# Attention output computed with queries on partitions, with the softmax denominator as a 17th value column

### What is the reference?

```python
def reference(x, tok_W, tok_b, Wqkv, Wo, bo, w_re, w_im, bias):     # x: 64 x 256 x 256
    h = concat(mean_over_4_frames(x), fourier_position) @ tok_W.T + tok_b   # 64 x 64 x 256
    q, k, v = split(layernorm(h) @ Wqkv)            # 16 heads of 16
    q, k = l2norm(rope(q)), l2norm(rope(k))
    attn = softmax(q @ k.T / sqrt(16))              # per sequence of 64 tokens and head
    h = h + (attn @ v) @ Wo + bo
    return h + real(ifft(fft(layernorm(h)) @ (w_re + i * w_im))) + bias
```

### What does the change do?

The matmuls of attn @ v take the exponentials as the stationary operand (64 keys x 64 queries) and 17 columns of values as the moving one, 16 values and a one, so that query positions come out on partitions and the denominator is a column of the result. The two sequences and the two heads of a pair use four quarters of the array. VectorE takes the reciprocal of the 16 denominators of a row and makes one multiplication; two PE transposes bring the result to the layout that the product with Wo needs, and it is split straight from PSUM, the low part on VectorE instead of GpSimd. The rows of Wo are reordered on the host to match, its scale has no minus sign any more, and the place of the new jobs in the orders is as below. The value copy is one instruction for both sequences. The order of ScalarE is otherwise unchanged, with `attn_high` last, and the denominators' own four matmuls are gone.

```diff
-        bank_av = bank("bank_av")
-        ps_av = bank_av[:, 0:D].rearrange("p (c t) -> p c t", c=C)
-        bank_den = bank("bank_den")
-        ps_den = bank_den[:, 0:D].rearrange("p (c t) -> p c t", c=C)
+        bank_av = bank("bank_av", (P, S, 512))
+        ps_av = bank_av[:, :, 0:H // 2 * (HD + 1)].rearrange("p q (i d) -> p q i d", d=HD + 1)
+        ps_oT = bank_av[:, 0, 0:D].rearrange("p (q n) -> p q n", q=S)
         bank_h = bank("bank_h")
...
         e = sb("e", [P, RING, G, C, A * T])
-        den_ln, den_r0, den_t, den_s = (
-            sb(name, [P, RING, D]) for name in ("den_ln", "den_r0", "den_t", "den_s"))
-        o_f, o_swap = sb("o_f", [P, RING, C, S, T]), sb("o_swap", [P, RING, C, S, T])
+        den_r = sb("den_r", [P, RING, S, H // 2])
+        o_n = sb("o_n", [P, RING, S, H // 2, HD])
         o_hi, o_lo = sb("o_hi", [P, RING, C, P], F32R), sb("o_lo", [P, RING, C, P], F32R)
...
-            def attn_low(n, m):
-                pool.wait_ge(o_hi_ok, n + 1)
-                if m >= RING:
-                    pool.wait_ge(attn_mm, n - RING + 1)
-                nc.gpsimd.tensor_tensor(o_lo[:, m % RING], o_f[:, m % RING].rearrange("p c q t -> p c (q t)"), o_hi[:, m % RING].bitcast(F32),
-                                        ALU.subtract).then_inc(o_lo_ok, 1)
             def residual1(n, m):
...
                 at(1, normalised)
-                at(-1, attn_low)
...
                 exp_of_ln(ss_ln[:, m % RING], ss_rs0[:, m % RING], -0.5, ss_ln_ok, ss_rs0_ok, n)
-            def den_guess_ln(n, m):
-                act.wait_ge(den_mm, n + 1)
-                nc.scalar.activation(den_ln[:, m % RING], bank_den[:, 0:D], ACT.Ln).then_inc(den_ln_ok, 1)
-            def den_guess(n, m):
-                exp_of_ln(den_ln[:, m % RING], den_r0[:, m % RING], -1.0, den_ln_ok, den_r0_ok, n)
...
             def attn_high(n, m):
-                act.wait_ge(o_placed_ok, n + 1)
+                act.wait_ge(oT_mm, n + 1)
                 if m >= RING:
                     act.wait_ge(attn_mm, n - RING + 1)
-                high(o_f[:, m % RING].rearrange("p c q t -> p c (q t)"), o_hi[:, m % RING], o_hi_ok)
+                high(ps_oT.rearrange("p q (b t) -> p b q t", b=2),
+                     o_hi[:, m % RING].rearrange("p b (q t) -> p b q t", q=S), o_hi_ok)
...
                     act.wait_ge(av_mm, n - RING + 1)
-                for q in range(S):
-                    rows = slice(q * T, (q + 1) * T)
-                    last = nc.scalar.activation(v_seq[rows, m % RING, :, q, :],
-                                                ps_v[rows].rearrange("p (h d) -> p h d", d=HD), ACT.Copy)
-                last.then_inc(v_ok, 1)
+                nc.scalar.activation(v_one[:, m % RING, :, 0:HD], ps_v.rearrange("p (h d) -> p h d", d=HD),
+                                     ACT.Copy).then_inc(v_ok, 1)
...
                 at(3, o_weight_high)
-                at(0, den_guess_ln)
-                at(0, den_guess)
                 at(3, h_guess_ln)
...
-            def den_newton_a(n, m):
-                dve.wait_ge(den_r0_ok, n + 1)
-                nc.vector.tensor_tensor(den_t[:, m % RING], bank_den[:, 0:D], den_r0[:, m % RING], ALU.mult).then_inc(den_t_ok, 1)
-            def den_newton_b(n, m):
-                dve.wait_ge(den_t_ok, n + 1)
-                nc.vector.scalar_tensor_tensor(den_s[:, m % RING], den_t[:, m % RING], 2.0, den_r0[:, m % RING],
-                                               ALU.subtract, ALU.mult).then_inc(den_s_ok, 1)
+            def den_inverse(n, m):
+                dve.wait_ge(av_mm, n + 1)
+                nc.vector.reciprocal(den_r[:, m % RING], ps_av[:, :, :, HD]).then_inc(den_r_ok, 1)
             def attn_normalised(n, m):
-                dve.wait_ge(den_s_ok, n + 1)
-                dve.wait_ge(av_mm, n + 1)
-                if m >= RING:
-                    dve.wait_ge(o_lo_ok, n - RING + 1)
-                nc.vector.tensor_tensor(o_f[:, m % RING].rearrange("p c q t -> p (c q t)"), bank_av[:, 0:D],
-                                        den_s[:, m % RING], ALU.mult).then_inc(o_f_ok, 1)
-            def attn_swapped(n, m):
-                wait_apart(dve, o_f_ok, n, pos_ok)
-                nc.vector.stream_shuffle(o_swap[:, m % RING], o_f[:, m % RING],
-                                         [(p + HD) % (2 * HD) for p in range(2 * HD)]).then_inc(o_swap_ok, 1)
-            def attn_placed(n, m):
-                wait_apart(dve, o_swap_ok, n, pos_ok)
-                for q in range(S):
-                    last = nc.vector.copy_predicated(o_f[:, m % RING, :, q, :],
-                                                     swap_mask[:, q:q + 1].unsqueeze(2).to_broadcast([P, C, T]),
-                                                     o_swap[:, m % RING, :, 1 - q, :])
-                last.then_inc(o_placed_ok, 1)
+                wait_apart(dve, den_r_ok, n, pos_ok)
+                if m >= RING:
+                    dve.wait_ge(oT_mm, n - RING + 1)
+                nc.vector.tensor_tensor(
+                    o_n[:, m % RING], ps_av[:, :, :, 0:HD],
+                    den_r[:, m % RING].unsqueeze(3).to_broadcast([P, S, H // 2, HD]), ALU.mult).then_inc(o_n_ok, 1)
+            def attn_low(n, m):
+                dve.wait_ge(o_hi_ok, n + 1)
+                if m >= RING:
+                    dve.wait_ge(attn_mm, n - RING + 1)
+                nc.vector.tensor_tensor(
+                    o_lo[:, m % RING].rearrange("p b (q t) -> p b q t", q=S),
+                    ps_oT.rearrange("p q (b t) -> p b q t", b=2),
+                    o_hi[:, m % RING].bitcast(F32).rearrange("p b (q t) -> p b q t", q=S),
+                    ALU.subtract).then_inc(o_lo_ok, 1)
...
                 at(3, h_moments)
-                at(0, den_newton_a)
                 at(-1, attn_added)
...
                 at(3, h_scaled)
-                at(0, den_newton_b)
+                at(0, den_inverse)
+                at(0, attn_normalised)
                 at(-1, g_newton_a)
...
                 at(3, o_weight_low)
-                at(0, attn_normalised)
+                at(0, attn_low)
                 at(-1, h1T_low)
                 at(0, mixing_low)
                 at(2, ss_newton_b)
-                at(0, attn_swapped)
                 at(2, ss_newton_c)
                 at(5, qkv_weight_low)
-                at(0, attn_placed)
                 at(5, pT_low)
...
-            def denominators(n, m):
-                pe.wait_ge(e_ok, n + 1)
+            def attended(n, m):
+                wait_apart(pe, e_ok, n, ident_ok)
+                pe.wait_ge(v_ok, n + 1)
                 if m == 0:
                     pe.wait_ge(half_ok, C)
                 else:
-                    pe.wait_ge(den_t_ok, n)
-                for r in range(P // 32):
-                    first = 2 * (r % 2) * T
-                    mm = nc.tensor.matmul(ps_den[32 * r:32 * r + 32], den_sel, e[:, m % RING, r // 2, :, first:first + 2 * T],
-                                          start=True, stop=True, tile_position=(0, 32 * r))
-                mm.then_inc(den_mm, 1)
-            def attended(n, m):
-                pe.wait_ge(e_ok, n + 1)
-                pe.wait_ge(v_ok, n + 1)
-                if m == 0:
-                    pe.wait_ge(half_ok, C)
-                else:
-                    pe.wait_ge(o_f_ok, n)
-                for c in range(C):
-                    for b in range(2):
-                        for r in range(P // 32):
-                            first = (2 * (r % 2) + b) * T
-                            mm = nc.tensor.matmul(
-                                ps_av[32 * r:32 * r + 32, c, b * T:(b + 1) * T],
-                                v_seq[:, m % RING, c * H // C + 2 * r + b].rearrange("p q d -> p (q d)"),
-                                e[:, m % RING, r // 2, c, first:first + T],
-                                start=True, stop=True, tile_position=(0, 32 * r))
+                    pe.wait_ge(o_lo_ok, n)
+                for i in range(H // 2):
+                    for q in range(S):
+                        rows = slice(q * T, (q + 1) * T)
+                        for b in range(2):
+                            h = 2 * i + b
+                            c, g, a = h // (G * A), h // A % G, h % A
+                            mm = nc.tensor.matmul(ps_av[b * T:(b + 1) * T, q, i, :],
+                                                  e[rows, m % RING, g, c, a * T:(a + 1) * T],
+                                                  v_one[rows, m % RING, h, :], start=True, stop=True,
+                                                  tile_position=(q * T, b * T))
                 mm.then_inc(av_mm, 1)
+            def attn_transposed(n, m):
+                pe.wait_ge(o_n_ok, n + 1)
+                for q in range(S):
+                    mm = nc.tensor.transpose(ps_oT[:, q, :], o_n[:, m % RING, q].rearrange("p i d -> p (i d)"), ident[:])
+                mm.then_inc(oT_mm, 1)
...
```

(28 more changed lines are left out.)

### What did one profiled run look like?

One profiled execution on the slowest core, in us unless ns is written; L12 is line 12 of the kernel. 1 busy time (PEld: TensorE's weight loads), 2 busy tenths in 40 slices (PEclk: granted clock), 3 DMA queues, 4 the chain that ended last, 5 costly groups with the idle time before them and its releaser, 6 DMA issues.

```text
span 431.6 us, 9515 instructions
## 1 busy us (share of the span) xinstructions
PE 318.6 (74%) x3106; PEld 229.2 (53%) x3106; DVE 361.7 (84%) x999; ACT 262.5 (61%) x709; POOL 252.2 (58%) x263
## 2 busy tenths in 40 slices
PE   1487978777777888887777777888877777787753
PEld 0245755555455666665555454666654555554442
DVE  2336679999999999999999999999999999996652
ACT  3124676767667766666767667766666767575430
POOL 4706556666666667666666666667666664554410
PEclk9997988999999888889999999888899999898665
DMA  7910100111111111101111111111111100000000
GB/s 259 356 50 0 51 2 12 51 63 61 63 63 62 61 61 61 56 30 46 50 61 61 61 61 61 61 61 61 53 33 47 53 12 14 14 14 13 14 12 24
DMA packets 11398, 24.25 MB, mean 56 GB/s; under 512 B 1324, under 2 KB 6766, under 8 KB 11374
## 3 DMA queue, kind: packets, MB, share of 16 engines
q1 hardware_dynamic: 10032, 22.29, 14.8%
q10 hardware_dynamic: 1342, 1.66, 1.2%
HBM read 19.75 MB, written 4.19 MB: 55 GB/s over the span
## 4 chain that ended last, share of the span: by engine, by line
DVE 45%; PE 28%; issue 12%; POOL 6%; ACT 3%; DMA 3%; ACTq 1%; POOLq 0%; DVEq 0%
PE bank_out L725 11%; DVE xn L504 9%; PE bank_h L725 5%; DVE q_sin L633 5%; DVE ss L641 4%; DVE o_f L611 3%; POOL o_lo L294 3%; DVE ss_nu L567 3%; DMA dft_sb<-dft 3%; DVE h L539 3%; DVE g_bn L482 2%; POOL qk_n L285 2%; PE bank_scores L731 2%; DVE den_s L590 2%; DVE o_swap L605 2%
## 5 line engine op out<-in xcount | busy, mean ns | idle before, releaser
L266 POOL TENSOR_TENSOR q_cos<-qk,const 128x512 f32<-128x512 f32 x32 | 40.7, 1272 | 66.8 <-ACT qk L441 66.8
L277 POOL TENSOR_TENSOR q_rot<-q_cos,q_sin 128x512 f32<-128x512 f32 x32 | 41.0, 1281 | 29.7 <-DVE q_sin L633 29.7
L731 PE MATMUL bank_out<-ident,xn 128*128 128x128 f32 x64 | 16.0, 337 | 46.3 <-DVE xn L504 46.3
L389 ACT ACTIVATE q_mask<-bank_scores,const 128x256 f32<-128x256 f32 x128 | 50.0, 480 | 0.0
L285 POOL TENSOR_TENSOR qk_n<-q_rot,ss_rs 128x512 f32<-128x512 f32 x32 | 35.4, 1108 | 19.1 <-DVE ss_rs L572 19.1
L246 POOL TENSOR_TENSOR pair_sum<-x_in 128x512 f32<-128x512 f32 x32 | 42.3, 1322 | 7.2 <-DMA x_in<-x 7.2
L611 DVE COPY_PREDICATED o_f<-const,o_swap 128x128 f32<-128x128 uint32 x64 | 42.2, 708 | 1.2
L346 ACT ACTIVATE h1T_hi<-bank_out 128x256 fp32r<-128x256 f32 x32 | 12.4, 386 | 47.3 <-PE bank_out L731 47.3
L294 POOL TENSOR_TENSOR o_lo<-o_f,o_hi 128x256 fp32r<-128x256 f32 x32 | 23.3, 729 | 30.1 <-ACT o_hi L346 30.1
L731 PEld LDWEIGHTS bank_out<-ident,xn 128*128 128x128 f32 x64 | 7.1, 156 | 60.9 <-DVE xn L504 60.9
L504 DVE TENSOR_SCALAR xn<-h,g_mv,g_rs 128x256 f32<-128x256 f32 x32 | 37.3, 1166 | 0.1
(11 more groups left out here) (106 smaller groups left out, 1135.0 us busy)
## 6 DMA issues: line engine op xcount, KB each, us to landing
x_in<-x SPq DMA_DIRECT2D x32, 512.0 KB, 3.3
out<-y SPq DMA_DIRECT2D x32, 128.0 KB, 1.7
w_raw<-w_qkv SPq DMA_DIRECT2D x1, 768.0 KB, 6.5
dft_sb<-dft ACTq DMA_DIRECT2D x1, 768.0 KB, 14.2
w_raw<-w_tok SPq DMA_DIRECT2D x1, 256.0 KB, 4.3
w_raw<-w_o SPq DMA_DIRECT2D x1, 256.0 KB, 9.8
w_freq<-w_re ACTq DMA_DIRECT2D x1, 256.0 KB, 11.0
w_freq<-w_im ACTq DMA_DIRECT2D x1, 256.0 KB, 12.2
```

What stands on the lines that cost most here:

```text
L266: nc.gpsimd.tensor_tensor(q_cos[:, m % RING].rearrange("p (h d) -> p h d", d=HD), qk[:, m % RING].rearrange("p (h d) -> p h d", d=HD), rop ...
L277: nc.gpsimd.tensor_tensor(q_rot[:], q_cos[:, m % RING], q_sin[:], ALU.add).then_inc(rot_ok, 1)
L389: last = nc.scalar.activation(q_mask[:, :, a, :], ps_qkT[:, 0:C, :], ACT.Copy, scale=head_mask[:, a:a + 1])
L731: mm = nc.tensor.transpose(ps[:, c, :], src[:, c * P:(c + 1) * P], ident[:])
```

### How long did it take before?

| what | value |
|---|---|
| time, median of 3 runs | 431.91 us (431.02 to 432.49) |
| span of the profiled execution | 431.6 us |
| busy share: PE, DVE, ACT, POOL | 74%, 84%, 61%, 58% |
| DVE busy in the windows 120 to 180, 180 to 240, 240 to 300 us | 56.38, 56.31, 55.96 of 60 us |
| granted TensorE clock in the same windows | 0.89, 0.97, 0.91 |
| one step: start of one `o_f<-bank_av,den_s` to the next | 199.72 to 211.43 us, 11.71 us |
| chain that ended last | DVE 45%, PE 28%, issue 12%, POOL 6% |
| DMA queues, busy share of 16 engines | 16% |

### What was expected?

VectorE, 94% busy, bounded the kernel before; after the change a cycle through ScalarE's attn_high and qk_n would set steps of 12.6 to 13.2 us, 1.2 more, times 30: 36 us, so 468 us, range 446 to 488.

### What happened to the run time?

Slower: a run takes 13.2% more time than it did.

| | time, us | ratio to before, with its 95% interval |
|---|---|---|
| before | 432.2 (431.02 to 432.63, 4 runs) | |
| after | 489.16 (486.92 to 491.23, 4 runs) | 1.1324 (1.1283 to 1.1364) |

The changed kernel is 57 us slower. The page of its profiled execution: span, busy time, and busy tenths in 40 slices.

The account below looks back on a forecast made before the run.

Parts of the forecast that it names:

- this cycle and its stall: VectorE's attn_low, placed before h1T_low and ss steps, waits for ScalarE's last job attn_high; VectorE idles 2.2 us per step.
- The work removed from VectorE: On VectorE, two predicated copies and three passes go, a subtraction and reciprocal come: 2.1 us less work per tile.
- the estimate of 0.2 us: Estimated time of the small reciprocal that the change adds on VectorE.
- The chain up to the q and k normalisation: After xn1 ends: attn_low starts at 3.2 us, ss steps follow at 3.9, qk_n on GpSimd at about 4.4.
- 2.0 more go by through its transposes and the projection: After qk_n's 1.11 us, 2.0 us to attn_added, which starts 7.5 us after xn1 ends instead of 6.35.
- The rest of the sum: Step terms 7.5 and 5.36 us, up to 0.3 for reciprocal and multiplication, perhaps some tenths for attended: 12.6 to 13.2.
- From h1 to the next xn1: From attn_added to the end of the next xn1: 5.36 us, plus up to 0.3 for reciprocal and multiplication.
- The number of steps: The loss of 1.2 us per step was multiplied by 30 steps, giving 36 us.
- The other side: If qk_n's path does not close the step: 11.3 us per step, near 420 us; chance of faster 0.15.
- The rival cause: Named for the experiments: longer attn @ v and two more TensorE transposes bound the step; moving attn @ v back gains 20 us.

### Why was the forecast right in its direction and wrong in its size?

Forecast were 468 us, with a range of 446 to 488; measured were 489.2, against 432.2 before.

**The main cause: an order that closes a cycle.** The change put the subtraction of the low part on VectorE ahead of h1T_low and the ss steps (which refine the inverse norms of q and k), while the copy it waits for, the high part, stayed last on ScalarE, behind the value copy and the exponentials of other tiles. Each step then ran xn1 (the normalised h1), its transpose and the value product, value copy, exponentials, high part, low part, h1T_low (the low part of the transposed xn1), and through the mixing product (xn1 with the frequency matrix), the embedding (which makes h of a later tile) and the projection back to the next xn1. VectorE stood idle 2.16 us ahead of the subtraction. With that subtraction moved four jobs later the kernel took 406.8 us, and with the high part moved up on ScalarE instead 407.6, against 489.2 as changed and 431.7 before. The order cost 82 us; the new layout in a better order is 25 us faster than the kernel before. The forecast had this cycle and its stall, 2.2 us, and so its direction is no luck.

**The work removed from VectorE: right in the number, in part by luck.** Forecast was 2.1 us per tile; its busy time fell by 2.16. But the second ss step alone fell from 0.73 to 0.18 us, because the stall had moved it away from a GpSimd pass, and that was not forecast. With the subtraction moved later, where that step takes 0.84 us again, VectorE's busy time is 310.0 us against 361.7 before, 1.6 us less per tile. The reciprocal, for which no row gave the estimate of 0.2 us, took 0.245.

**The chain up to the q and k normalisation: right, slightly long.** The subtraction was forecast 3.2 us after xn1 and came after 2.92, since exponentials and high part follow one another more closely than their durations add up; the normalisation on GpSimd was forecast at 4.4 and came at 4.14.

**The step that failed: "2.0 more go by through its transposes and the projection".** So much was to pass from the end of the normalisation of q and k to the start of h1 on VectorE. In the kernel before, the same stretch took 2.55 us (202.83 to 205.38), of which TensorE waited 0.52 for the low part from GpSimd; without that wait, which the change removes, it is 2.03:

```profile
204.40 0.36 PE L725 MATMUL bank_out<-w_hi,o_hi 128*128 128x256 f32 x1 [0.52 <-POOL o_lo L294]
```

After the change it measured 2.98 us (212.06 to 215.04). The forecast left out that the mixing product and the embedding stand ahead of those transposes on TensorE. They too wait for the late h1T_low, and after 2.5 idle us they ran at a granted clock of 0.50: 2.73 us for 12 matmuls, so that the transposes began 1.26 us after the normalisation was done. With ten idle-filling matmuls per step, and the wait of VectorE as it was, the clock stayed at 1.00, the 12 took 1.61 us, the stretch 1.75 us (210.02 to 211.77), and the kernel took 450.3 us. By this test the lower clock is worth 39 us of the 82 that the order cost, more than the 21 by which 489 exceeds the forecast 468, and it is the part not forecast.

**The rest of the sum was too long, which hid part of the miss.** At the full clock the terms measured 4.05, 1.06, 1.75 and 5.50 us, 12.36 in all; the forecast's terms, 7.5 and 5.36, add to 12.86, and to 13.16 with reciprocal and multiplication, so its lower bound of 12.6 lies under its own terms. Had the clock not fallen, 468 would have been 18 us too high.

**From h1 to the next xn1: right.** Forecast was 5.36 plus up to 0.3 us; it measured 5.50 (215.04 to 220.54).

**The number of steps: right.** In the steady middle a step took 13.66 us in the mean and 11.79 before. The two profiled spans differ by 57.8 us, which is 31 times that difference of 1.87; forecast were 30 steps. The forecast had 1.2 us more per step; the upper end of its range stands for 1.9, and the time came out just above it.

**The other side, a time near 420 us,** needed a path through the normalisation that doesn't close the step. It does close it: with the ten extra matmuls per step the wait at the subtraction stayed at 2.08 us while this path got shorter (the normalisation's end to h1 from 2.98 to 1.75 us), and the step fell from 13.66 to 12.38 us.

**The rival cause,** the longer attn @ v product (1.12 us for 64 matmul records in the trace, against 0.65 for 32; the program issues half as many) ahead of the q and k product: with the product put back behind it the kernel took 504.3 us, not less. Its place helps.

### What carries over to other kernels?

When a job moves to another engine or another place in an in-order queue, follow what it waits for, and what stands behind it, all the way round the step; a job that waits for the last item of another engine's order belongs behind everything that doesn't need it. A fall of busy time on the engine that was the bottleneck is worth something only once that cycle is open. When such a wait leaves TensorE idle, price the matmuls behind it at half the clock as well as at the full one, and ask whether they then close the step. A stall also changes which passes of two engines meet, so a busy time that comes out as forecast doesn't prove the sum behind it.

### What did the runs show of the hardware?

- More matmuls made the kernel faster by 39 us: ten 128x512 products that nothing reads, in 2.5 us that were idle, kept the granted clock at 1.00 where it had been 0.50. In the kernel before, a granted clock of 0.50 over the first nine of the same 12 matmuls (188.80 to 190.80) went with a step of 11.80 us, against 11.71 and 11.79 at 1.00: the same loss of rate is free where TensorE has slack.
- The length of the idle time alone doesn't say how much of what follows is slow. With attn @ v put back behind the q and k product, TensorE was idle for 2.45 to 2.53 us ahead of the mixing product in every step from 102 to 317 us, and the 12 matmuls ran at a mean granted clock of anything from 0.50 to 0.78; in one of these steps the value product, too, was mostly at the lower level (0.54 from 211.90 to 213.80).
- A VectorE operation can take four times as long beside GpSimd. The second ss step on 128x32 elements, with two SBUF inputs, took 0.73 us in the kernel before (mean of 17), 0.18 in the changed one, where it no longer meets GpSimd's `q_rot`, and 0.84 with the subtraction moved later, where it starts at 209.04 inside `q_rot` (208.55 to 209.83) and ends at 209.88. The Trainium skill, "SBUF — State Buffer", section "SBUF: two separate sides", calls the port pair that the two engines share an exclusive lock, on which the loser blocks; an end 0.05 us behind that of `q_rot` agrees. So the stall shortened this step by 0.55 us, and the better order lengthens it again; what that is worth in the kernel's time no run shows.
- The cost goes to whichever operation meets the pass. The write of xn1 takes 1.21 us inside GpSimd's `q_cos` (205.65 to 206.86, against 205.44 to 206.71). With attn @ v put back, another operation meets `q_cos`, a product of 128x1 elements: it takes 0.85 us in the mean instead of 0.15, and the write of xn1 behind it 0.40.
